# Window attention from small products, sums of exponentials by TensorE, and a chunk loop that covers all tiles

### What is the reference?

```python
# layer 0, per head and chunk of 16 tokens (scan over the 16 chunks of an image)
kk = jnp.einsum('bhid,bhjd->bhij', ki, ki)
T = eye + jnp.where(strict, bi[..., :, None] * kk, 0.0)
rhs = bi[..., None] * (vi - jnp.einsum('bhcd,bhde->bhce', ki, S))
U = jax.scipy.linalg.solve_triangular(T, rhs, lower=True)
O = einsum(qi, S) + einsum(jnp.where(incl, qk, 0.0), U)
S_new = S + jnp.einsum('bhcd,bhce->bhde', ki, U)

# layer 1: 32 windows of 64 tokens, 12 heads of 16 channels, scale 4
q, k, v = (proj(Wq), proj(Wk), proj(Wv))
attn = jnp.einsum('bhwnld,bhwnmd->bhwnlm', q, k) / SCALE + rel_pos_bias[:, rel_coords]
p = jax.nn.softmax(attn, axis=-1)
o = jnp.einsum('bhwnlm,bhwnmd->bhwnld', p, v)
y = o @ Wo_w.T + Wo_b          # added to the layer's input
```

### Which lines change?

In the chunk stage the loop of TensorE has eight passes and covers all sixteen tiles; only one `apply_t` stays ahead of it and one `turn_r` behind it. Semaphores start at one higher counts, set by small memsets of GpSimd, and one further `apply_t` in the last pass works on old data that nobody reads.

In the window stage keys are no longer copied for each head: q and k of a group of 32 channels (two heads) are multiplied in products of 32 rows, where ScalarE has written k twice, once with the even heads alone and once with the odd. The exponentials of two heads are transposed together, six transposes for twelve, without having been divided. A product of the transposed exponentials with blocks of values (128x32) gives the mix, and one with a block of ones gives the sums, spread over the channels as the mix is. VectorE inverts these sums (96x256) and multiplies the mix with them on its way to the output projection, which follows each pair one round later. GpSimd keeps only the clearing of buffers. The row of ones in `tT` is written in the scan stage. The columns of Wv and of the position table are reordered on the host to fit.

```diff
@@ -519,7 +519,10 @@
 
         @block.gpsimd
         def _(g):
-            g.memset(spare[:, :], 0.0).then_inc(rt_free, 1)
+            g.memset(R[:, 1, :], 0.0).then_inc(r_ready, 1)
+            for n, first in enumerate((wu_copied, mn_taken, y0_ready, rt_free, rt_free)):
+                g.memset(spare[:, n:n + 1], 0.0).then_inc(first, 1)
+            g.memset(spare[:, 5:6], 0.0).then_inc(primed, 1)
             for i in range(I):
                 if i >= 2:
...
@@ -575,26 +577,21 @@
 
             def turn_r(i, s):
 
-                pe.wait_ge(r_ready, i + 1)
-                pe.wait_ge(rt_free, i + 1)
+                pe.wait_ge(r_ready, i + 2)
+                pe.wait_ge(rt_free, i + 2)
                 for hf in range(2):
                     ins = pe.transpose(c.ps[0:HALF, RTB, hf * P:(hf + 1) * P], R[:, s, hf * HALF:(hf + 1) * HALF], c.ident[:, :])
                 ins.then_inc(rt_done, 1)
 
+            pe.wait_ge(primed, 1)
             apply_t(0, 0, False)
-            apply_t(1, 1, False)
-            outer(0, 0, False)
-            apply_p(0, 0, False)
-            with pe.Fori(0, I // 2 - 1) as u:
+            with pe.Fori(0, I // 2) as u:
                 for s in range(2):
-                    i = 2 * u + 1 + s
-                    apply_t(i + 1, s)
-                    outer(i, 1 - s)
-                    apply_p(i, 1 - s)
-                    turn_r(i - 1, s)
-            outer(I - 1, 1)
-            apply_p(I - 1, 1)
-            turn_r(I - 2, 0)
+                    i = 2 * u + s
+                    apply_t(i + 1, 1 - s)
+                    outer(i, s)
+                    apply_p(i, s)
+                    turn_r(i - 1, 1 - s)
             turn_r(I - 1, 1)
 
...
@@ -717,6 +719,8 @@
         @block.gpsimd
         def _(g):
             g.memset(Sbd[:, 0, 0, :, :, :], 0.0).then_inc(blank, 1)
+            g.memset(c.tT[HALF:HALF + 1, :, :], 1.0).then_inc(ones_row, 1)
+            g.wait_ge(ones_row, 1)
...
@@ -1324,26 +1328,27 @@
 
     nc = c.nc
     with ExitStack() as scope:
+        VRING, SRING, NJ = 4, 3, HH
         qs = c.sb("qs", [HALF, 2, 2, P], F32, scope)
-        ks = c.sb("ks", [HALF, 2, 2, P], F32, scope)
-        kbd = c.sb("kbd", [HALF, 2, 2, HH, P], F32, scope)
-        DIAG = HALF + HD
-        VRING = 4
-        vbd = c.sb("vbd", [P, VRING, 2, HH * DIAG], F32, scope)
-        sc = c.sb("sc", [P, 2, NH, WL], F32, scope)
-        pbd = c.sb("pbd", [P, 2, NH, 2 * WL], F32, scope)
-        mx = c.sb("wmx", [P, 2, NH], F32, scope)
-        sm = c.sb("wsm", [P, 2, NH], F32, scope)
-        PTs = c.sb("PTs", [P, NH, P], F32, scope)
+        ke = c.sb("ke", [HALF, 2, 2, 2, P], F32, scope)
...
@@ -1360,99 +1365,87 @@
                 ins.then_inc(qk_done, 1)
                 if w:
                     pe.wait_ge(v_taken, w)
-                for ci in range(2):
-                    ins = pe.matmul(c.ps[:, V, 0:D], c.tT[0:HALF, ci, tok], WT[0:HALF, 2, ci, :], start=(ci == 0), stop=(ci == 1))
+                for win in range(2):
+                    for ci in range(2):
+                        for e in range(2):
+                            ins = pe.matmul(c.ps[wn(e), V, win * HALF:(win + 1) * HALF],
+                                            c.tT[0:HALF, ci, w * P + win * WL:w * P + (win + 1) * WL],
+                                            WT[0:HALF, 2, ci, e * HALF:(e + 1) * HALF],
+                                            start=(ci == 0), stop=(ci == 1), skip_group_check=True)
                 ins.then_inc(v_done, 1)
 
             def scores(w):
                 r = w % 2
-                pe.wait_ge(kbd_ready, w + 1)
+                pe.wait_ge(qk_taken, w + 1)
                 if w:
                     pe.wait_ge(s_taken, w)
-                for win in range(2):
-                    for hf in range(2):
-                        ins = pe.matmul(c.ps[win * WL:(win + 1) * WL, S + hf, 0:HH * WL], qs[:, r, hf, win * WL:(win + 1) * WL],
-                                        kbd[:, r, hf, :, win * WL:(win + 1) * WL], start=True, stop=True)
+                for of in range(2):
+                    for gg in range(3):
+                        for win in range(2):
+                            ins = pe.matmul(c.ps[wn(win), S + gg, of * P:(of + 1) * P].rearrange("p (e k) -> p e k", e=2),
+                                            qs[sl(gg), r, of, wn(win)], ke[sl(gg), r, of, :, wn(win)], start=True, stop=True)
                 ins.then_inc(s_done, 1)
 
             def turn(w):
-                pe.wait_ge(p_ready, 2 * (w + 1))
+                pe.wait_ge(exped, w + 1)
                 if w:
                     pe.wait_ge(pt_ready, w)
-                for h in range(NH):
-                    ins = pe.transpose(c.ps[:, TP + h // 4, (h % 4) * P:(h % 4 + 1) * P], pbd[:, w % 2, h, :], c.ident[:, :])
+                for j in range(NJ):
+                    ins = pe.transpose(c.ps[:, TP + j // 4, (j % 4) * P:(j % 4 + 1) * P],
+                                       sc[:, w % SRING, 2 * j:2 * j + 2, :].rearrange("p e k -> p (e k)"), c.ident[:, :])
                 ins.then_inc(turned, 1)
 
             def mix(w):
                 pe.wait_ge(pt_ready, w + 1)
                 pe.wait_ge(v_taken, w + 1)
                 if w:
-                    pe.wait_ge(o_taken, w)
+                    pe.wait_ge(y_taken, w)
+                for of in range(2):
+                    for win in range(2):
+                        for gg in range(3):
+                            ins = pe.matmul(c.ps[sl(gg), O, of * P + win * WL:of * P + (win + 1) * WL],
+                                            vbd[:, w % VRING, win, gg * 2 + of, :, :].rearrange("p e d -> p (e d)"),
+                                            PTs[:, gg * 2 + of, wn(win)], start=True, stop=True)
+                for gg in range(3):
+                    ins = pe.matmul(c.ps[sl(gg), Z, Y_COL:Y_COL + 2 * P], both[:, :, :].rearrange("p e d -> p (e d)"),
+                                    PTs[:, 2 * gg:2 * gg + 2, :].rearrange("p j t -> p (j t)"), start=True, stop=True)
+                ins.then_inc(o_done, 1)
+
+            def out_project(i):
+                pe.wait_ge(o_taken, i + 1)
                 for hf in range(2):
-                    for h in range(HH):
-                        ins = pe.matmul(c.ps[0:HALF, O, hf * P:(hf + 1) * P], vbd[:, w % VRING, hf, h * HALF:(h + 1) * HALF],
-                                        PTs[:, hf * HH + h, :], start=(h == 0), stop=(h == HH - 1))
-                ins.then_inc(o_done, 1)
-
-            pe.wait_ge(prep, 3)
+                    K = HALF + hf
+                    ins = pe.matmul(c.ps[:, O, Y_COL:Y_COL + D], oT[0:K, hf, i * P:(i + 1) * P],
+                                    WT[0:K, 3, hf, :], start=(hf == 0), stop=(hf == 1))
+                ins.then_inc(y_done, 1)
+
             pe.wait_ge(c.window_loaded, 16 * 5)
+            pe.wait_ge(ones_set, 3)
             project(0)
             project(1)
             scores(0)
             project(2)
             scores(1)
             for w in range(NP):
-                turn(w)
                 if w + 3 < NP:
                     project(w + 3)
+                if w:
+                    out_project(w - 1)
+                turn(w)
                 if w + 2 < NP:
                     scores(w + 2)
                 mix(w)
-            pe.wait_ge(o_taken, NP)
-            for i in range(I):
-                if i >= 2:
-                    pe.wait_ge(y_taken, i - 1)
-                for hf in range(2):
-                    K = HALF + hf
-                    ins = pe.matmul(c.ps[:, O + i % 2, 0:D], oT[0:K, hf, i * P:(i + 1) * P],
-                                    WT[0:K, 3, hf, :], start=(hf == 0), stop=(hf == 1))
-                ins.then_inc(y_done, 1)
+            out_project(NP - 1)
 
         @block.gpsimd
         def _(g):
-            g.memset(vbd[:, :, :, :], 0.0).then_inc(prep, 1)
-            g.wait_ge(prep, 1)
-            g.memset(pbd[:, :, :, :], 0.0).then_inc(prep, 1)
-            g.wait_ge(prep, 2)
-            g.memset(oT[HALF:HALF + 1, :, :], 1.0).then_inc(prep, 1)
-
...
+            g.memset(both[:, :, :], 0.0).then_inc(ones_set, 1)
+            g.wait_ge(ones_set, 1)
+            for e in range(2):
+                g.memset(both[wn(e), e, :], 1.0).then_inc(ones_set, 1)
+                g.wait_ge(ones_set, 2 + e)
+            for r in range(VRING):
+                g.memset(vbd[:, r, :, :, :, :], 0.0).then_inc(prep, 1)
...
                 src = c.ps[0:HALF, QK, :].rearrange("c (n f p) -> c n f p", n=2, f=2)
-                a.activation(qs[:, r, :, :], src[:, 0], ACT.Copy, scale=HD ** -0.5)
-                a.copy(ks[:, r, :, :], src[:, 1]).then_inc(qk_taken, 1)
+                for e in range(2):
+                    a.activation(ke[:, r, :, e, :], src[:, 1], ACT.Copy, scale=c.par[0:HALF, e:e + 1])
+                a.activation(qs[:, r, :, :], src[:, 0], ACT.Copy, scale=HD ** -0.5).then_inc(qk_taken, 1)
 
```

(158 more changed lines are left out.)

### What does the profiler show before the change?

One profiled execution on the slowest core, in us unless ns is written; L12 is line 12 of the kernel. 1 busy time (PEld: TensorE's weight loads), 2 busy tenths in 40 slices (PEclk: granted clock), 3 DMA queues, 4 the chain that ended last, 5 costly groups with the idle time before them and its releaser, 6 DMA issues. The chain is left out here.

```text
span 837.5 us, 27925 instructions
## 1 busy us (share of the span) xinstructions
PE 631.5 (75%) x12306; PEld 559.9 (67%) x12306; DVE 330.7 (39%) x863; ACT 256.6 (31%) x541; POOL 289.6 (35%) x306
## 2 busy tenths in 40 slices
PE   5968700567769697859998237999998757999992
PEld 3745600467759575849998236888877757999982
DVE  4444882234535245231111714656664441111112
ACT  4333410123335332302222213434431323444422
POOL 4335800001117600012332057687871202434420
PEclk9985955559985555559999558999999557999997
DMA  3000203000009820200111279000000201111115
GB/s 105 1 0 23 58 4 75 4 4 0 0 19 332 206 49 21 85 19 25 38 38 33 78 178 317 1 2 1 1 1 1 76 0 29 39 39 39 43 29 156
DMA packets 32170, 45.44 MB, mean 54 GB/s; under 512 B 4724, under 2 KB 25461, under 8 KB 32101
## 3 DMA queue, kind: packets, MB, share of 16 engines
q1 hardware_dynamic: 25044, 35.19, 14.0%
q0 software_dynamic: 4768, 7.87, 3.4%
q10 hardware_dynamic: 2288, 1.40, 0.7%
HBM read 30.46 MB, written 10.32 MB: 49 GB/s over the span
## 5 line engine op out<-in xcount | busy, mean ns | idle before, releaser
L1091 PE MATMUL ps<-xTb,w1sb 96*128 96x128 f32 (+1 forms) x552 | 67.1, 279 | 0.0
L541 PE MATMUL ps<-KV,Xp 32*32 32x32 f32 x1536 | 19.0, 207 | 62.1 <-DVE Xp L645 47.4
L1091 PEld LDWEIGHTS ps<-xTb,w1sb 96*128 96x128 f32 (+1 forms) x552 | 65.3, 195 | 0.0
L541 PEld LDWEIGHTS ps<-KV,Xp 32*32 32x32 f32 x1536 | 17.3, 119 | 65.8 <-issue 65.8
L1451 POOL TENSOR_TENSOR pbd<-sc,wsm 64x768 f32<-64x768 f32 x32 | 47.0, 1468 | 28.4 <-DVE wsm L1519 27.0
L1436 POOL TENSOR_TENSOR kbd<-ks,hmask 96x768 f32<-96x768 f32 x32 | 53.2, 1682 | 7.3 <-ACT ks L1472 5.0
L1393 PEld LDWEIGHTS ps<-PTs,vbd 128*96 128x96 f32 x384 | 42.3, 163 | 12.0 <-issue 7.8
L155 PE MATMUL ps<-ident,XN 128*96 128x128 f32 x96 | 27.5, 425 | 28.4 <-DVE XN L130 28.4
L1101 PE MATMUL ps<-W,hTb 128*128 x276 | 48.5, 326 | 0.0
L1393 PE MATMUL ps<-PTs,vbd 128*96 128x128 f32 x384 | 45.8, 276 | 3.2 <-DVE tT L1528 1.6
L1061 POOL DMA_INDIRECT y_b<-yob,invb x23 | 22.7, 987 | 73.5 <-DVE yob L1171 73.5
(11 more groups left out here) (279 smaller groups left out, 1449.0 us busy)
## 6 DMA issues: line engine op xcount, KB each, us to landing
W<-in_L_ffn_w SPq DMA_DIRECT2D x32, 576.0 KB, 17.5
A<-row SPq DMA_DIRECT2D x16, 102.0 KB
tT<-in_x SPq DMA_DIRECT2D x16, 96.0 KB, 3.7
b2b<-in_L_ffn_b SPq DMA_DIRECT2D x2, 768.0 KB, 17.7
y_a<-zeros SPq DMA_DIRECT2D x1, 1536.0 KB
xn_a<-XN SPq DMA_DIRECT2D x4, 384.0 KB, 2.5
XN<-y_a SPq DMA_DIRECT2D x4, 384.0 KB, 4.2
xn_b<-XN SPq DMA_DIRECT2D x4, 384.0 KB, 2.5
```

Source lines behind the costliest of these rows:

```text
L541: ins = pe.matmul(out[sl(r), h], Xp[sl(r), s, slot(h), :, :].rearrange("p e m -> p (e m)"), kv[sl(r), s, :, h, :], start=True, stop=True)
L1091: ins = pe.matmul(c.ps[:, self.H_BANK + 2 * s + f // 3, (f % 3) * P:(f % 3 + 1) * P], w1, self.xT[0:K, s, hf, :], start=(hf == 0), stop=(h ...
```

### How long did it take before?

| | |
|---|---|
| median of three runs | 840.25 us |
| profiled execution: its time, its span | 839.34 us, 837.5 us |
| busy: TensorE matmul, VectorE, ScalarE, GpSimd | 631.5, 330.7, 256.6, 289.6 us |
| mean granted TensorE clock | 0.794 of full |
| window stage, 533 to 597 us (64 us): TensorE, VectorE, GpSimd busy | 64.0, 41.1, 50.7 us, granted clock 1.00 |
| window stage, 497 to 511 us (14 us): TensorE busy | 13.03 us, granted clock 0.81 |
| after the last mix, 631 to 640 us (9 us): TensorE busy | 6.90 us, granted clock 1.00 |
| chunk stage, 148 to 165 and 165 to 187 us: granted clock | 0.50 and 0.55 |
| chunk stage, 187 to 232 us: granted clock | 1.00 |
| chunk stage: VectorE's first operation on a tile starts at | 157.8, 167.3, 177.5, 185.2, 189.9, 195.0 us, and 4.8 us apart on average after |

### What was predicted before the run?

In the window attention a ring of waits, 8.9 us a pair, was to replace TensorE's 7.95 us pace as the bound. The sum was 840 - 7 (window stage) - 4 (chunk stage) = 829 us, range 814 to 870.

### What happened to the run time?

The kernel now needs 4.4% more time.

The kernel after the change takes 875.66 us (median of four runs, 868.76 to 880.14), against 837.99 us (median of four runs, the three given ahead and one more) for the kernel before in the same comparison. The ratio is 1.0445, with a 95% interval of 1.0349 to 1.0542: slower by 4.4%. The profiled execution took 879.82 us, its span is 877.6 us, and the mean granted clock is 0.714 (0.794 before).

The account below looks back on a forecast made before the run.

Parts of the forecast that it names:

- The ring of waits: Window attention: scores, VectorE's softmax and y addition, mix, reciprocal and out-projection form a cycle of 8.9 us a pair, against 7.95.
- TensorE's own work: Window attention: TensorE's dense work falls to about 5.2 us a pair, estimated from the durations of the old products.
- The clock: Window stage: some cycles in which the granted clock falls take 4 us off the gain of about 11 us.
- the half clock through the whole stage: Window stage: idle TensorE drops the clock to 0.5, pairs take 12 or 13 us, kernel near 880 us; no separate chance.
- The start of the stage: Window stage, ahead of the first projection: almost all of TensorE's 11.6 us wait for GpSimd's clearing of buffers goes.
- The end of the stage: Window stage: the out-projections, about 9 us alone at the end, are hidden but for one, 7 us won.
- the last two pairs: End of the window attention: these pairs have no new scores and save 6 us.
- The chunk stage: The peeled first tile joins the loop; one slow first-pass tile fewer, 10 us against 4.8 later, gives about 4 us.
- The window stage: Whole window attention: a gain of about 11 us, less 4 for the clock, leaves 7 us.

### Why was the prediction wrong?

**The main cause.** The change made TensorE's work in the window attention shorter and the order of waits longer. VectorE adds the output projection y of the last pair behind the softmax work (add bias, maximum, subtract: 2.9 us) of the pair two ahead, and TensorE's mix waits for that addition. So TensorE idles 3.4 us in every pair, and the granted clock, 1.00 in the steady part of this stage before, drops to a mean of 0.64. A pair takes 13.3 us on average against about 8 us before, and the window stage 218.1 us against 165.8. Changing the order of two calls on VectorE, with all the small products kept, gave 809.1 us against 875.7 us, with pairs of 7.45 us at a clock of 0.99. That is 67 us for the wait and the clock it costs: 41 us for the clock (see below), and 26 us for the order of waits at full clock.

**The ring of waits (right).** The prediction found this ring and put it at 8.9 us a pair at full clock, from VectorE's rows, a reciprocal of 1.75 us scaled from one of 384 elements, and estimates for TensorE (the terms as listed add up to 8.8). The reciprocal took 1.754 us. The ring at full clock was measured at 9.36 us, with TensorE's idle time filled by products that nobody reads. TensorE's own work was put at 5.2 us a pair; with the two calls exchanged, at a clock of 0.99, it was 5.7 us (71.74 us busy in 93, at 7.45 us a pair).

**The clock (the step that failed).** The prediction took off 4 us for "some cycles in which the clock falls"; the clock cost 41. It gave the half clock through the whole stage as the way to a slow end, near 880 us, and left that outside its range, which ended at 870. Something close to that slow end is what came, with a mean clock of 0.64 and a pair of 13.3 us, where the prediction had 12 or 13 for this case. The ring at full clock leaves TensorE without work for over 3 us at a stretch in each pair, and the trace of the kernel after shows the consequence: in the idle time of one pair (609.0 to 612.3 us) the clock is 0.87 on average, and the mix that follows (612.3 to 614.3 us) runs at 0.50. Its price was measured: the filled idle time brought the clock to 1.00, the pair from 13.3 to 9.36 us, and the kernel from 875.7 to 834.7 us, 41 us. The Trainium skill (TensorE: Matmul & The Clock Gate, section "HAM oscillation — how this bites in real kernels") describes a kernel whose TensorE waits in every tile for a transfer and begins the next tile at the slow clock. This trace agrees for most pairs, with a wait for VectorE of 3.44 us in place of the transfer: behind it the projections took 3.73 us in eight of eleven pairs, and 2.61 to 3.17 us in the other three, against 1.91 us in the kernel before.

**The start of the stage (right).** The prediction counted most of the wait of 11.6 us for GpSimd's clearing as won. It was: 1.3 us are left, and from the stage's start to its first mix the kernel took 36.1 us before and 25.8 us after, 10.3 us less. Nothing further was won there, as both took 25.2 us from the first projection to the first mix. The old kernel's clock rose about 5 us after its first projection (0.50, then 0.97). The new one's stayed at 0.50 for 25 us of TensorE work without a gap:

```profile
497.00:502.00 5.00, 5.00 (x22) 4.95 (x23) 0.00 (x0) 0.73 (x3) 0.59 (x1) 0.50 1.04 246
502.00:507.00 5.00, 5.00 (x37) 3.83 (x36) 0.93 (x1) 2.46 (x5) 4.64 (x4) 0.97 1.05 248
```

for the kernel before, and for the kernel after:

```profile
472.70:478.00 5.30, 5.28 (x33) 4.80 (x34) 0.00 (x0) 1.16 (x4) 1.42 (x4) 0.50 0.88 223
478.00:483.00 5.00, 5.00 (x38) 4.50 (x38) 0.00 (x0) 1.67 (x5) 0.00 (x0) 0.50 1.05 259
...
493.00:498.00 5.00, 5.00 (x54) 3.84 (x55) 0.34 (x1) 3.37 (x7) 0.00 (x0) 0.50 1.00 377
```

(In each row the number ahead of the last two is the granted clock.) Why the clock rose late is open. It is not the wait for the addition of y, which first holds up a mix at 508.9 us, and the kernel with the two calls exchanged has the same slow start (0.50 for the first 25 us). At least two things differ at that point, the form of the v products and the 11.6 us in which the old kernel's TensorE had no work ahead of its first projection; no run varied either alone.

**The end of the stage (half right).** The output projections behind the last mix did become short: 13.1 us from the end of the last mix to the end of the stage before, about 5 us after; the prediction had 7 us won. It also had 6 us won in the last two pairs, which have no new scores. They took 8.1 us each at a clock of 0.50, against 5.7 us before, so about 5 us were lost there instead.

**The chunk stage (right way, too small).** The prediction had 4 us for the loop that covers all tiles, as one tile less at the 10 us of a first pass. The chunk stage gained 16 to 17 us in the traces, and with the new chunk stage alone the kernel took 822.7 us against 841.0. The missed part is a move in ScalarE's order: the copy of k and v for the tile two ahead now stands before ScalarE's waits and not behind them. Before, TensorE waited 12.0 us in all for that copy; with the copy put back late the kernel took 831.7 us, so it is worth 9 us. The rewritten loop gave twice what was predicted, 8.2 us in the traces. The prediction read the slow first tiles as a matter of the first pass over the code alone, but they also ran at a granted clock of 0.50 to 0.65 (165 to 187 us), and with the new loop the clock was at 1.00 from 175 us on. Which of the two gave how much is open.

**Together.** The window stage cost 52.3 us where a gain of 7 was predicted: 10.3 us were won up to the start of the first mix, 71.3 us lost from there to the start of the last (185.0 us against 113.8), and 8.7 us won behind it. The chunk stage gave 15.8 us where 4 were predicted. The small products were not at fault: the kernel with the new chunk stage and the old attention took 822.7 us, and the one with both and the two calls exchanged 809.1 us, so the new attention in that order is a gain of 13.6 us.

### What carries over to other kernels?

When a stage bound by TensorE is made cheaper, draw the ring of waits again, with each engine's program order in it: one small operation (0.35 us here) that stands behind a long one on its engine can hold up TensorE by the length of the long one. Add up TensorE's longest idle stretch in that ring (3.4 us here), and price the stage at both clock levels before you give a range. In this kernel the wait is there because the mix and y share one PSUM bank, so look at who reads a shared buffer and how early that read can be issued.

The Trainium skill (PSUM — Partial Sum Buffer, section "PSUM bank collisions raise a hardware error") says that two engines must not use one bank in the same 32 partitions at once, even at different columns. The mix and y lie in one bank at different columns here; no run of this study shows such a collision.

### What did the hardware show that I had not expected?

- TensorE was busy for 25 us without a gap, most of it on products of 96x96 by 128 columns, at a granted clock of 0.50, in a stage whose earlier form reached 0.97 after 5 us, with the same products for q and k.
- Work that nobody reads made a kernel faster: eleven products in each of fourteen pairs, 2.64 us a pair, took the kernel from 875.7 to 834.7 us.
- Products of 32 rows by 64 columns are cheap at full clock: twelve of 128 columns each, which make the scores of a pair, took 0.68 us together, where the four old ones of 384 columns, 1536 in all like the new, took 1.52 us.
- A VectorE reciprocal costs far more than other operations of its size: 1.754 us for 256 elements a partition, read from PSUM, and 2.553 us for 384, where a subtraction over 768 took 0.96 us.
